# Value projection in slots between the query and key products, router columns beside the value weights, and four buffers in the output stage

### Which function is being tuned?

```python
x = L0_attn_x                                    # (4, 2048, 512)
xn = _layernorm(x, axis=-1)
s = _L0_attn_ref(xn, L0_attn_W_qkv, L0_attn_W_out)
# q, k, v = split(xn @ W_qkv.T) by 16 heads of 32; q, k = rope(q), rope(k)
# o = softmax(causal(q @ k.T / sqrt(32))) @ v;   s = o @ W_out.T
g = _silu(_L0_ffn_ref(xn, L0_ffn_router_w, L0_ffn_router_b, L0_ffn_we_gate, L0_ffn_we_up, L0_ffn_we_down))
# router_logits = xn @ router_w + router_b;  top 2 of 8, softmax over the two
# each expert: (silu(rows @ gate) * (rows @ up)) @ down, weighted and added to the token's row
x = x + s * g
```

### Which lines change?

In the projection the router's 8 weight columns are stored behind the value weights. The 520 columns are computed as two halves of 260, for one token tile in each of four slots: a slot holds the two halves of a query or key pair, two of the next chunk's transposes (in slots 1 and 2), and then both value halves. The separate router products and the logits' transposes are gone; VectorE adds the bias to the copied logits at the end of the chunk. Statistics are taken two chunks ahead, in the last slot. The values are stored tile by tile.

The attention output is stored in chunk order, so that a partition's 8 KB for one chunk lie together. In the output stage a partition holds four neighbouring tokens, so x and the result are moved in 8 KB pieces too. Row numbers and weights of the tokens are therefore turned on TensorE at the start of the experts, stored, and loaded again in the new order by four transfers with 16-byte pieces. The output stage has four buffers of everything but PSUM, the result is built in place, W_out is loaded when the last raw expert weights have been used, and the loads of attention and x for the first chunks are issued when the last block's weights are free (the fourth chunk's after the expert rows are stored).

```diff
-    attn_d = dram("attnT", (NIT, P, T), f32)
+    attn_d = dram("attnT", (NCH, P, NG, CH), f32)
+    tok_d = dram("of_tokens", (4, NTOK), f32)
...
-        w = [sb(f"w_part{n}", [P, KD, OC], f32r) for n in range(2)]
-        rw = [sb(f"rw_part{n}", [P, KD, E], f32r) for n in range(2)]
-        rb_sb = sb("rb_sb", [E, 1], f32)
+        w = [sb(f"w_part{n}", [P, KD, OC + E], f32r) for n in range(2)]
+        rw = [w[n][:, :, OC:OC + E] for n in range(2)]
+        rb_sb = sb("rb_sb", [P, E], f32)
...
+            statistics(1, 0, 1)
             with dve.Fori(0, B) as b:
                 for c, j, b1, j1 in chunks(b):
-                    statistics(c + 1, b1, j1)
                     normalise(c + 1, b1, j1)
-                    dve.wait_ge(qk_full, c * 2 * NPAIR + UP)
                     cs, sn = cos_sb[:, j * CH:(j + 1) * CH], sin_sb[:, j * CH:(j + 1) * CH]
                     for r in range(NPAIR):
                         q, m = c * NPAIR + r, r % 2
                         dve.wait_ge(rots, (q - 1 if r else q) * 2 + UP)
                         for h, factors in ((0, (cs, sn)), (1, (sn, cs))):
                             dve.wait_ge(qk_full, q * 2 + h + 1 + UP)
                             for half in range(2):
                                 nc.vector.tensor_tensor(prod[:, m, h, half, :], qkp[2 * m + h][:, :],
                                                         factors[half], ALU.mult).then_inc(prods, 1)
-                            if 2 * r + h < KD:
-                                low_part(c + 1, j1, 2 * r + h)
+                            if 0 <= 2 * (r - 1) + h < KD:
+                                low_part(c + 1, j1, 2 * (r - 1) + h)
                         if r:
                             rotated_low(c, r - 1)
-                        if r == 1:
-                            dve.wait_ge(rt_full, 2 * c + 2 + UP)
-                            nc.vector.tensor_copy(logits[:, bass.ds(c * TPC, TPC), :],
-                                                  vp[0][:, 0:TPC * E].rearrange("p (t e) -> p t e", e=E)).then_inc(lg_cp, 1)
+                        if r == NPAIR - 1:
+                            statistics(c + 2, b + (j + 2) // CPB, (j + 2) % CPB)
                     rotated_low(c, NPAIR - 1)
+                    dve.wait_ge(v_cp, (c + 1) * 2 * TPC + UP)
+                    bias = rb_sb[:, :].rearrange("p (o e) -> p o e", o=1).to_broadcast([P, TPC, E])
+                    nc.vector.tensor_tensor(logits[:, bass.ds(c * TPC, TPC), :], v_sb[:, :, D:D + E], bias,
+                                            ALU.add).then_inc(lg_cp, 1)
...
-                    act.wait_ge(v_out, c * 16 + UP)
-                    for t in range(TPC):
-                        act.wait_ge(v_full, c * TPC + t + 1 + UP)
-                        nc.scalar.activation(v_sb[:, t, :], vp[t % 2][:, :], ACT.Copy).then_inc(v_cp, 1)
-                        if t == 1:
-                            deviation(c + 1, j1)
-                    act.wait_ge(v_cp, (c + 1) * TPC + UP)
-                    act.dma_start(rows(v_d, c), v_sb[:, :, :]).then_inc(v_out, 16)
-                    act.wait_ge(rt_full, 2 * c + 1 + UP)
-                    nc.scalar.activation(lt[:, j % 2, :], vp[0][0:E, :], ACT.Identity, bias=rb_sb[:, 0:1])\
-                        .then_inc(lt_cp, 1)
-                    store_rows(c + 1, j1)
-                    act.wait_ge(qk_full, c * 2 * NPAIR + UP)
-                    for k in range(KD - 1):
-                        high_part(c + 1, j1, k)
+                    deviation(c + 1, j1)
+                    act.wait_ge(lg_cp, c + UP)
                     for r in range(NPAIR):
                         q, m = c * NPAIR + r, r % 2
-                        act.wait_ge(qk_out[m], (c * 2 + r // 2) * 64 + UP)
                         for h in range(2):
+                            if 0 <= 2 * (r - 1) + h < KD:
+                                high_part(c + 1, j1, 2 * (r - 1) + h)
+                        for h in range(2):
+                            if h == 0:
+                                act.wait_ge(v_out[r], c * 16 + UP)
+                            act.wait_ge(v_full, (c * TPC + r) * 2 + h + 1 + UP)
+                            nc.scalar.activation(v_sb[:, r, h * HALF:(h + 1) * HALF], vp[h][:, 0:HALF],
+                                                 ACT.Copy).then_inc(v_cp, 1)
+                            if h == 0:
+                                act.wait_ge(qk_out[m], (c * 2 + r // 2) * 64 + UP)
                             rotated(c, r, h)
+                        act.wait_ge(v_cp, (c * TPC + r + 1) * 2 + UP)
+                        act.dma_start(v_d[bass.ds(c * CH + r * P, P), :], v_sb[:, r, 0:D]).then_inc(v_out[r], 16)
                         if r == 0:
-                            high_part(c + 1, j1, KD - 1)
-            act.wait_ge(v_out, NCH * 16 + UP)
+                            store_rows(c + 1, j1)
...
-                    pe.wait_ge(lg_cp, c + UP)
-                    for t in range(TPC):
-                        pe.wait_ge(v_cp, c * TPC + max(0, t - 1) + UP)
-                        for m, (k, (a, w2)) in enumerate([(k, p) for k in range(KD) for p in PASSES]):
-                            last = nc.tensor.matmul(vp[t % 2][:, :], xT[n][a][:, k, t * P:(t + 1) * P],
-                                                    w[w2][:, k, 2 * D:3 * D], start=m == 0, stop=m == 3 * KD - 1)
-                        last.then_inc(v_full, 1)
-                    pe.wait_ge(v_cp, c * TPC + TPC - 1 + UP)
-                    for m, (k, (a, w2)) in enumerate([(k, p) for k in range(KD) for p in PASSES]):
-                        last = nc.tensor.matmul(vp[0][0:E, :], rw[w2][:, k, :], xT[n][a][:, k, :],
-                                                start=m == 0, stop=m == 3 * KD - 1)
-                    last.then_inc(rt_full, 1)
                     for r in range(NPAIR):
                         for h in range(2):
@@ -473,17 +457,17 @@
                                 last = nc.tensor.matmul(qkp[2 * (r % 2) + h][:, :], w[w2][:, k, col:col + P],
                                                         xT[n][a][:, k, :], start=m == 0, stop=m == 3 * KD - 1)
                             last.then_inc(qk_full, 1)
-                            if (r, h) == (0, 1):
-                                pe.wait_ge(lt_cp, c + 1 + UP)
-                                pe.sem_inc(passed, 1)
-                                for u in range(TPC):
-                                    last = nc.tensor.transpose(vp[0][:, u * E:(u + 1) * E],
-                                                               lt[:, n, u * P:(u + 1) * P], ident_sb[0:E, 0:E])
-                                last.then_inc(rt_full, 1)
-                            if 2 * r + h < KD:
-                                turn(c + 1, j1, 2 * r + h)
+                            if 0 <= 2 * (r - 1) + h < KD:
+                                turn(c + 1, j1, 2 * (r - 1) + h)
+                        for half in range(2):
+                            pe.wait_ge(v_cp, c * 2 * TPC + max(0, 2 * r + half - 1) + UP)
+                            col = 2 * D + half * HALF
+                            for m, (k, (a, w2)) in enumerate([(k, p) for k in range(KD) for p in PASSES]):
+                                last = nc.tensor.matmul(vp[half][:, 0:HALF], xT[n][a][:, k, r * P:(r + 1) * P],
+                                                        w[w2][:, k, col:col + HALF], start=m == 0,
+                                                        stop=m == 3 * KD - 1)
+                            last.then_inc(v_full, 1)
...
-                    sp.dma_start(attn_d[bass.ds(it, 1), :, n * CH:(n + 1) * CH].rearrange("o p t -> (o p) t"),
-                                 ot[:, n % 2, :]).then_inc(ot_out[n % 2], 16)
+                    sp.dma_start(attn_d[bass.ds((it // NG) * CPB + n, 1), :, bass.ds(it % NG, 1), :]
+                                 .rearrange("o p g t -> (o p) (g t)"), ot[:, n % 2, :]).then_inc(ot_out[n % 2], 16)
...
+        sp.wait_ge(tok_cp, 1 + UP)
+        sp.dma_start(tok_d.rearrange("s (t q) -> t s q", q=P), turned[:, :, :]).then_inc(tok_out, 16)
+        sp.wait_ge(tok_out, 16 + UP)
+        for s in range(4):
+            sp.dma_start(tok4[:, s, :, :], tok_d[s:s + 1, :].rearrange("o (c p t) -> (o p) c t", p=P, t=TPC))\
+              .then_inc(tok_in, 16)
...
+        nc.vector.tensor_copy(rows_f[:, :, :], pos[:, :, :]).then_inc(rows_cp, 1)
...
+        act.wait_ge(tok_tr, 1 + UP)
+        nc.scalar.activation(turned[:, :, :].rearrange("t s q -> t (s q)"), yps[0][0:NT, :], ACT.Copy).then_inc(tok_cp, 1)
...
+        pe.wait_ge(rows_cp, 1 + UP)
+        for s in range(4):
+            src = rows_f[:, s, :] if s < 2 else wts[:, s - 2, :]
+            last = nc.tensor.transpose(yps[0][0:NT, s * P:(s + 1) * P], src, ident_sb[:, :])
+        last.then_inc(tok_tr, 1)
...
+        engine.wait_ge(tok_in, 4 * 16 + UP)
...
+    def raw_weights_free(sp):
```

(68 more changed lines are left out.)

### Where does the old version spend its time?

One profiled execution on the slowest core, in us unless ns is written; L12 is line 12 of the kernel. 1 busy time (PEld: TensorE's weight loads), 2 busy tenths in 40 slices (PEclk: granted clock), 3 DMA queues, 4 the chain that ended last, 5 costly groups with the idle time before them and its releaser, 6 DMA issues. The chain is left out here.

```text
span 4441.1 us, 94604 instructions
## 1 busy us (share of the span) xinstructions
PE 4273.4 (96%) x26716; PEld 2827.3 (64%) x26716; DVE 2945.6 (66%) x5386; ACT 2340.1 (53%) x4728; POOL 2392.1 (54%) x2516
## 2 busy tenths in 40 slices
PE   7999994999999999999999999989999999999898
PEld 5777773555555555545545455459999999999633
DVE  4555557777677777767777777637666676767465
ACT  2222220555555555555555555567777777777311
POOL 2334332788878888878888788751111111111454
PEclk9999995999999999999999999989999999999999
DMA  4555555243323434314434224248888888888797
GB/s 173 197 172 181 183 192 131 73 104 94 94 65 83 101 94 103 87 55 102 99 94 102 68 72 103 68 135 246 245 246 246 246 246 246 246 246 246 225 346 274
DMA packets 419083, 702.41 MB, mean 158 GB/s; under 512 B 40720, under 2 KB 146320, under 8 KB 412432
## 3 DMA queue, kind: packets, MB, share of 16 engines
q1 hardware_dynamic: 346768, 522.41, 42.3%
q0 software_dynamic: 26880, 88.10, 6.2%
q10 hardware_dynamic: 45184, 88.61, 5.4%
HBM read 487.71 MB, written 210.24 MB: 157 GB/s over the span
## 5 line engine op out<-in xcount | busy, mean ns | idle before, releaser
L1051 DVE TENSOR_REDUCE attend_piece_max<-attend_s_psum 128x1 f32<-128x512 f32 (+3 forms) x2560 | 1432.4, 603 | 533.5 <-PE attend_s_psum L1137 519.4
L1109 ACT ACTIVATE attend_probsT<-attend_t_psum 128x512 f32<-128x512 f32 (+3 forms) x2560 | 1237.1, 536 | 968.2 <-PE attend_t_psum L1160 924.3
L1000 POOL TENSOR_TENSOR attend_prob_sums<-attend_probsT 128x512 f32<-128x512 f32 (+1 forms) x1024 | 1211.3, 1212 | 393.8 <-ACT attend_probsT L1109 393.0
L1137 PE MATMUL attend_s_psum<-attend_operands_k_rows,attend_operands_q_rows 96*128 96x512 f32 (+3 forms) x2560 | 1038.1, 409 | 1.2 <-DVE attend_piece_max L1051 1.2
L1160 PE MATMUL attend_t_psum<-attend_operands_q_rows,attend_operands_k_rows 98*128 98x512 f32 (+3 forms) x2560 | 1014.0, 407 | 4.6 <-ACT attend_probsT L1109 2.7
L1343 POOL TENSOR_TENSOR experts_hidden_part<-experts_hidden,experts_hidden_part 128x256 fp32r<-128x256 f32 x284 | 218.8, 770 | 998.6 <-ACT experts_hidden_part L1400 998.6
L1311 DVE TENSOR_TENSOR experts_weights_part<-experts_raw,experts_weights_part 128x512 fp32r<-128x512 f32 x852 | 582.6, 722 | 121.0 <-ACT experts_weights_part L1306 114.3
L1160 PEld LDWEIGHTS attend_t_psum<-attend_operands_q_rows,attend_operands_k_rows 98*128 98x128 f32 x2560 | 498.6, 196 | 180.5 <-ACT attend_probsT L1109 104.2
L1170 PE MATMUL attend_o_psum<-attend_probsT,attend_operands_v_blocks 128*32 128x512 f32 (+3 forms) x5120 | 603.4, 543 | 3.6 <-ACT attend_o_sum L1115 3.4
L1137 PEld LDWEIGHTS attend_s_psum<-attend_operands_k_rows,attend_operands_q_rows 96*128 96x128 f32 x2560 | 508.4, 199 | 126.8 <-DVE attend_piece_max L1051 69.9
L1306 ACT ACTIVATE experts_weights_part<-experts_raw 128x512 fp32r<-128x512 f32 x852 | 492.3, 618 | 0.0
(11 more groups left out here) (133 smaller groups left out, 4164.3 us busy)
## 6 DMA issues: line engine op xcount, KB each, us to landing
experts_raw<-in_wg SPq DMA_DIRECT2D x71, 1024.0 KB, 5.2
experts_raw<-in_wu SPq DMA_DIRECT2D x71, 1024.0 KB, 5.2
experts_raw<-in_wd SPq DMA_DIRECT2D x71, 1024.0 KB, 7.8
attend_operands_k_rows<-kT_parts SPq DMA_DIRECT2D x48, 1024.0 KB, 14.2
attend_operands_q_rows<-qT_parts SPq DMA_DIRECT2D x192, 256.0 KB, 5.1
experts_x_rows<-sorted_rows SPq DMA_DIRECT2D x284, 128.0 KB, 7.3
expert_rows<-experts_y_rows ACTq DMA_DIRECT2D x71, 512.0 KB, 6.3
qT_parts<-project_rotated_part SPq DMA_DIRECT2D x128, 256.0 KB
```

The source lines that it names most:

```text
L1000: nc.gpsimd.tensor_tensor(dst, first, pt[:, b % PR, 0:w], ALU.add).then_inc(added, 1)
L1051: nc.vector.tensor_reduce(mx[:, s, h, t, piece:piece + 1], s_ps[i % SU][:, 0:w], AX, ALU.max).then_inc(s_used, 1)
L1109: nc.scalar.activation(pt[:, i % PR, 0:w], t_ps[i % TR][:, 0:w], ACT.Exp, scale=SCALE)\
L1137: last = nc.tensor.matmul(dst[:, 0:w], qt[c][0:KQ, h, t * P:(t + 1) * P], kt[par][0:KQ, h, piece * CH:piece * CH + w], start=piece < c, st ...
```

### How fast was the old version?

| | before |
|---|---|
| time, median of 3 runs | 4445.66 us (4444.78 to 4447.04) |
| time of the profiled execution | 4442.8 us |
| span of the profile | 4441.1 us |
| TensorE matmul (PE) busy | 4273.4 us, 96% |
| TensorE weight load (PEld) busy | 2827.3 us, 64% |
| VectorE (DVE) busy | 2945.6 us, 66% |
| ScalarE (ACT) busy | 2340.1 us, 53% |
| GpSimd (POOL) busy | 2392.1 us, 54% |
| mean granted TensorE clock | 0.981 |
| DMA | 702.41 MB, mean 158 GB/s |

### What was expected?

The prediction took TensorE to bound the projection, and its products alternating with loads of attention and x the output stage. Terms -45, -28 and +20 summed to -53, about 4393 us, range 4364 to 4424.

### Faster or slower?

The edit saved 2.3% of the run time.

The changed kernel takes 4343.52 us (median of 4 runs, 4340.54 to 4344.2) against 4445.81 us, a ratio of 0.9769 with a 95% interval of 0.9752 to 0.9785: 102 us less, about twice what was forecast, and 20 us below the forecast range.

The account below looks back on a forecast made before the run.

Parts of the forecast that it names:

- 45, 28, 0 and a loss of 20: Projection 45 us faster, output stage 28 us faster, attention unchanged, entry of the experts 20 us slower.
- the wait in the projection: Value products waited 21.5 us for ScalarE's copies; a slot between copies should give back some 5 us.
- the small loads: Entry of the experts: four loads in 16-byte pieces, queued before the second block's rows and weights, cost 20 us net.
- an estimate of 187 us for the new halves: Projection: 1,536 products of 260 columns at 0.122 us each, replacing 236.7 us of value and router products.
- a possible 43 us: Output stage: products starting when the experts' last product ends, at 4166, could end the span at 4398 instead of 4441.
- fear that the bytes would bind: Output stage: four buffers issue loads earlier, but bytes stay the same and queues are nearly full, so only 28 us counted.
- the queue's mean of 87 ns a packet: Entry of the experts: price from 346,768 packets in 42.3% of 16 engines' span, making the loads 44 us, likely less.
- the first block would cover some 18: Entry of the experts: the first block hides some 18 us of the 16-byte loads' 44, leaving 20 counted.

### Why the direction was right and the size was not

**The main cause.** Of the 100 us by which the profiled span fell, 68 lie in the projection, 35 in the output stage and 9.5 in the attention, while 11 were lost at the entry of the experts. In the projection the router's products are gone and TensorE hardly waits any more; in the output stage earlier loads keep TensorE busy without a gap. With the old projection put back alone the kernel took 4414.1 us, so the projection's share is shown: 71 us of 102. The forecast had 45, 28, 0 and a loss of 20, -53 in sum, from 4364 to 4424 us; the kernel takes 4343.5 us. The forecast was too slow by 23 us in the projection, 9.5 in the attention, 9 at the entry and 7 in the output stage. In two places its mechanism was wrong: it took the wait in the projection for one that a slot shortens a little, and it priced and placed the small loads wrongly. The attention it put at nothing.

**Projection, products.** The forecast set an estimate of 187 us for the new halves against the rows of the value and router products (189.7 and 47.0 us), 50 us less, and took 10 off since rows of a pipelined engine overlap. This term came out nearly as forecast. Summed in the traces from the start of each product to the start of the next, waits left out, value and router products took 231.5 us before (187.1 and 44.4) and the halves 187.7 after: 43.8 us less, for a forecast of 40. Rows and steps differ by 5 us here and not by 10. Issued again in the changed kernel, the router's products cost 45.3 us in the projection's stretch (577.05 to 622.30) and some 46 in the kernel. The forecast left out the transposes of the turned logits (5.4 us by the same sum). Query and key halves and the next chunk's transposes took another 5 us less than before (386.8 instead of 391.9); why was not taken apart.

**Projection, waits.** This is the step of the projection that failed. The forecast gave back 5 of the 21.5 us in which value products stood idle (20.0 of them for ScalarE's copies, 1.5 for VectorE). After, no value product waits, and TensorE is idle for 6.5 us of its 577 instead of 20.0 of 645: 13.5 came back. What ends the wait is not the shorter copy but the order. ScalarE runs its work in order, and ahead of the value copies stand the rotated pairs of the chunk before, which must wait until the q and k stores of two pairs earlier have landed. With the pairs bunched, before, ScalarE waited 147.9 us for those stores (the waits view of the projection: engine, line, what it waited for, us, times, longest):

```profile
ACT project_rotated_part L391 <- DMA qT_parts<-project_rotated_part: 147.9, 30, 5.9
```

With a value tile behind each pair, after, it waited 69.5 us in sum, never over 3.5:

```profile
ACT project_rotated_part L394 <- DMA qT_parts<-project_rotated_part: 48.5, 20, 3.5
ACT project_rotated_part L394 <- DMA kT_parts<-project_rotated_part: 21.0, 9, 2.9
```

So TensorE's stop was the store's time, handed on by ScalarE. With the value tiles moved to the head of the chunk again, and the router columns kept, ScalarE waited 151.1 us for the stores, TensorE 71.7 us for the copies, and the kernel took 4440.81 us; its projection was 33 us longer than in the kernel before (678.0 against 645.1). So without the slots the router columns lose time here. Two banks that hold two halves of one tile let TensorE run 2.9 us ahead of the copies, and two whole tiles before had let it run 5.7; its mean stop grew from 1.3 to 4.8 us a chunk, of which this accounts for 2.8. The two parts of the change do not add; the slots are what lets the columns count. Slots with the old value tiles were not run. Of the projection's 68 us, 44 are thus the value and router products, 13.5 the idle time, 5.4 the logits' transposes and 5 the other products.

**Output stage.** The mechanism was right: products of 14 us a chunk waited for loads issued too late, and earlier loads free them. The forecast had a possible 43 us and counted 28 for fear that the bytes would bind; 35 came. TensorE worked 150.0 of 150 us in the middle of the stage, against 139.2 before, and the transfers went from 334 to 382 GB/s. The new layout as a whole has no part in it: with the old 2 KB pieces and the four buffers kept, the kernel took 4341.24 us, no slower, at 375 GB/s with TensorE busy for 148.2 of 150 us, so up to that rate the bytes did not bind. Which of the four buffers, the in-place result and the loads ahead of the stage did it was not tried one by one. What is left of the possible 43 us is a late first product (4103.8, where the experts' products had ended at about 4101.7) and a last gather that lands at 4327.5, after the last product: from the start of the last product to the end of the span it takes some 16 us instead of 9. The chain of waits now goes through GpSimd's gathers, which finish within 2 us of TensorE's products, so quicker products alone could win little more here (an inference from the chain; no run tried it).

**Entry of the experts.** The forecast priced 8,192 pieces of 16 bytes at the queue's mean of 87 ns a packet, 44 us, and counted 20, since the first block would cover some 18. The price and the cover were both wrong. The pieces are far cheaper. The nine microseconds around them (2878 to 2887 us of the span):

```profile
DMA packets 9395, 0.68 MB, mean 76 GB/s; under 512 B 8322, under 2 KB 9395, under 8 KB 9395
...
q1 hardware_dynamic: 9395, 0.68, 81.2%
```

81.2% of 9 us on 16 engines, shared by 9,395 packets, is 12.4 ns each; the 8,192 packets of 16 bytes by themselves took 8.7 ns each, 4.4 us of 16 engines instead of 44. 87 ns was the price of packets of 1.5 KB. What the table does cost is a position in the queue: the second block's weights were issued only at 2886.47, after the table's store (2.56 us) and loads, 21 us after the attention's last products; before, it was 8 us. ScalarE, which splits these weights, stood 10.1 us for them (0.0 before), and VectorE behind it. These two also make the first block's hidden rows, so TensorE stood 7.89 us inside the first block, after three of its four pairs of gate and up products: the first block covered nothing of the delay but was held up by it. With table and layout taken out the kernel took 4330.03 us, 11.2 us less than with the table alone. So the change is 11 to 13 us slower than it could be, for a layout that gives nothing.

**Attention.** The forecast had no term for it, and it ended 9.5 us sooner after its first score with the same products. But for 0.5 us the traces differ only in its last 135 us: before, TensorE waited there 2.85 us for ScalarE, which stood 3.24 us in one place with nothing that the profile shows to wait for, and the granted clock was 0.54 for 10 us at 2893. With the old projection back it took 2204.7 us, half way; with the changed projection and the router's products issued again, 2208.3; with the values at the head of the chunk, 2200.5. So it does not go with the projection alone, and part of it may be chance of the one profiled execution. Why those stops fell away stays open.

### What carries over to other kernels?

Where an engine shows a wait for a copy, follow the copy's engine back in its own order: here the wait behind the wait was a store's landing, and moving work between its users was worth more than shortening the copy. On an engine that runs without gaps, price removed and added products alike at their step from start to start; rows of busy time hold overlap (236.7 us here, where the steps add up to 231.5). Price small transfers by packets of their own size, and ask first what they push back in their queue, and whose work that holds up; and try a wider layout by itself, since it can cost more than it gives when another engine is the limit.

### What did the runs show of the hardware?

Short stops cost more than their length. With the value tiles at the head of each chunk TensorE stood still for about 5 us in each of 15 chunks, and the granted clock over the projection was 0.94, 1.2 GHz for part of each chunk (0.51 from 420 to 425 us, behind the stop that ended at 418.87): its products took 602.9 us of busy time instead of 570.6. The stops of 1.0 to 2.1 us before left the mean at 1.00.

Weight loads from a tile read at a stride of 16 bytes took 309 ns each instead of 196, and they ran behind products of 592 ns: with contiguous weights and 2 KB pieces the kernel took the same time (4341.2 us). The strided loads, after (count | busy us, mean ns | idle before):

```profile
L1632 PEld LDWEIGHTS combine_s_psum<-combine_wo,combine_attn_chunk 128*128 128x128 f32 x512 | 157.9, 309 | 65.8 <-issue 4.7
```

The Trainium skill, SBUF — State Buffer, section "Door 1: The DMA port swizzle", says that each access that goes on to a new 16-byte line of SBUF pays a penalty; the trace agrees, with these 113 ns more for 128 columns.
